# Moving the steps of a software-pipelined attention loop, and unpacing its scatters

**Profile.** How to read it: one execution, slowest core, us unless ns; L and a number is a source line. 1 busy time by engine, 2 the same in 40 slices (tenths; PEclk the granted TensorE clock), 3 DMA queues, 4 the chain that set the end, 5 groups by cost and what they waited for, 6 DMA issues and landing times. The chain is left out here.

```text
span 3011.5 us, 51327 instructions
## 1 busy us (share of the span) xinstructions
PE 2538.0 (84%) x17745; PEld 1725.0 (57%) x17918; DVE 1798.7 (60%) x5704; ACT 1370.1 (45%) x2419; POOL 923.6 (31%) x863
## 2 busy tenths in 40 slices
PE   3788888888899759999999954788888888888897
PEld 2455555555565448888888842344454554554444
DVE  3667777777767344444444434767666676667651
ACT  2455555555455423333333311455555555555553
POOL 2425544455434210000000013444333333434400
PEclk7899889999999879999999976799999999999998
DMA  4665566556653466776776743444444333344420
GB/s 127 189 191 161 185 212 193 179 179 191 207 147 119 139 227 237 253 260 235 255 260 234 255 144 105 128 118 132 127 133 130 113 113 113 113 119 128 119 72 15
DMA packets 261846, 493.73 MB, mean 164 GB/s; under 512 B 25608, under 2 KB 192904, under 8 KB 251656
## 3 DMA queue, kind: packets, MB, share of 16 engines
q1 hardware_dynamic: 243736, 437.07, 46.7%
q0 software_dynamic: 17904, 54.02, 5.2%
HBM read 301.48 MB, written 188.35 MB: 163 GB/s over the span
## 5 line engine op out<-in xcount | busy, mean ns | idle before, releaser
L625 ACT ACTIVATE a_pr<-a_bank 128x512 f32<-128x512 f32 (+1 forms) x1152 | 640.4, 574 | 562.2 <-PE a_bank L991 309.2
L879 DVE CUSTOM_DVE_ANT_0 a_junk<-a_bank,a_smask 128x256 bf16<-128x256 f32 (+3 forms) x1536 | 656.6, 464 | 383.1 <-PE a_bank L1088 377.2
L1088 PE MATMUL a_bank<-a_kst,a_qst 96*128 96x256 bf16 (+3 forms) x2048 | 458.8, 298 | 142.4 <-DVE a_nmax L879 58.2
L1114 PE MATMUL a_bank<-a_qst,a_kst 98*128 98x256 bf16 (+3 forms) x2048 | 445.4, 291 | 41.1 <-ACT a_pr L625 37.7
L1132 PE MATMUL a_bank<-a_pr,a_va 128*32 128x256 f32 (+3 forms) x4096 | 360.9, 428 | 50.1 <-ACT a_pr L625 43.0
L1088 PEld LDWEIGHTS a_bank<-a_kst,a_qst 96*128 96x128 bf16 x2048 | 169.4, 101 | 393.2 <-DVE a_nmax L879 126.0
L1389 PE MATMUL e_bank<-e_xh,e_w 128*128 128x512 f32 x1248 | 390.9, 394 | 1.4 <-DVE e_xl L1370 1.4
L991 PE MATMUL a_bank<-a_mask,a_identb 128*128 128x128 bf16 (+2 forms) x979 | 287.1, 293 | 0.0
L1114 PEld LDWEIGHTS a_bank<-a_qst,a_kst 98*128 98x128 bf16 x2048 | 181.1, 101 | 166.5 <-ACT a_pr L625 95.6
L1389 PEld LDWEIGHTS e_bank<-e_xh,e_w 128*128 128x128 f32 x1248 | 229.4, 189 | 48.8 <-DVE e_xl L1370 1.8
L1389 PE MATMUL e_bank<-e_xl,e_w 128*128 128x512 f32 x624 | 246.2, 395 | 0.0
(11 more groups left out here) (171 smaller groups left out, 4615.6 us busy)
## 6 DMA issues: line engine op xcount, KB each, us to landing
e_w<-ws_dram SPq DMA_DIRECT2D x39, 2048.0 KB, 9.4
a_parts_dram<-a_parts SPq DMA_DIRECT2D x224, 256.0 KB, 3.6
a_qst<-a_parts_dram SPq DMA_DIRECT2D x128, 384.0 KB, 7.5
a_kst<-a_parts_dram SPq DMA_DIRECT2D x128, 384.0 KB, 8.9
e_w<-ws_dram SPq DMA_DIRECT2D x39, 1024.0 KB, 6.1
a_parts_dram<-a_parts SPq DMA_DIRECT2D x32, 768.0 KB
ws_dram<-a_ws SPq DMA_DIRECT2D x24, 1024.0 KB
e_xg<-xs SPq DMA_DIRECT2D x39, 512.0 KB, 6.7
```

Of the source, the lines that this page charges most:

```text
L625: nc.scalar.activation(pr[b][:, h:h + per, :], TB_[at % 2][:, 0:per * w].rearrange("p (h w) -> p h w", h=per), ACT.Exp, scale=scale).then_ ...
L879: last = nc.vector.tensor_tensor_reduce(junk[:, at % 2, j * w:(j + 1) * w], SB_[at % 2][:, j * w:(j + 1) * w], smask[:, T - w:T], scale=-1 ...
L1088: last = nc.tensor.matmul(out[:, j * w:(j + 1) * w], q[0:ROWS, hh, qb * P:(qb + 1) * P], k[0:ROWS, hh, k0:k0 + w], start=not whole or j == ...
L1114: nc.tensor.matmul(out[:, j * w:(j + 1) * w], k[0:AUG, hh, b * P:(b + 1) * P], q[0:AUG, hh, q0:q0 + w], start=(j == 0), stop=False, skip_g ...
```

**Starting point.**

- median of 3 runs: 3008.32 us (3006.61 to 3009.61)
- profiled execution, own time: 3013.24 us
- its span: 3011.5 us
- TensorE matmul busy: 2538.0 us, 84%
- TensorE weight load: 1725.0 us, 57%
- VectorE busy: 1798.7 us, 60%
- ScalarE busy: 1370.1 us, 45%
- GpSimd busy: 923.6 us, 31%
- mean granted TensorE clock: 0.928
- stack load (a_kst) from issue to landing, median: 8.9 us

**Task.**

```python
x = L0_attn_x                                           # [16, 512, 256]
x = x + _L0_attn_ref(_layernorm(x), Wqkv, Wout)         # 16 heads of 16, rotary, window of 128
x = x + _L0_ffn_ref(_layernorm(x), ...)                 # router: top 2 of 8 experts, each a gated MLP (512)
x = x + _L1_attn_ref(_layernorm(x), ...)                # 16 heads of 16, xpos rotary, causal, biases
x = x + _L1_ffn_ref(_layernorm(x), weight)              # ternary weight, 256 x 256
```

**Modification.** Most positions in `turn` are new, for both loops. The eight scatters stand at 0.115 to 0.213 of a turn instead of 0.20 to 0.585, and no longer wait for the count of exponentials. In the mixed loop the gathers, mixes and statistics of a sequence move about 0.2 of a turn ahead, with larger distances between gather and mix, and the bias addition (shift) moves from 0.70 to 0.50. The steps back, out, add, stats2, turn2, last and final move ahead by 0.015 to 0.05, and the norm of the next sequence from 0.12 to 0.03. No tile, buffer, shape or arithmetic changes.

```diff
--- before.py
+++ after.py
@@ -148,7 +148,7 @@
         s, m, o = i + 1, i + 2, i - 1
         out = []
         if 0 <= i < B:
-            out += [(0.05, ("minus", i, 1, 0)), (0.19, ("minus", i, 1, 1))]
+            out += [(0.05, ("minus", i, 1, 0)), (0.205, ("minus", i, 1, 1))]
             main = main_steps(i)
             out += main
             done = {st[2]: pos for pos, st in main if st[0] == "PV" and st[3] == NT - 1}
@@ -157,57 +157,59 @@
                 if g < NG - 1:
                     out += [(done[g] + 0.035, ("flip", i, g)), (done[g] + 0.055, ("scale", i, g))]
         if 0 <= o < B:
-            out += [(0.02, ("flip", o, NG - 1)), (0.04, ("scale", o, NG - 1)), (0.08, ("back", o, 0)),
-                    (0.105, ("back", o, 1)), (0.13, ("out", o, 0)), (0.15, ("out", o, 1)), (0.155, ("add", o, 0)),
-                    (0.175, ("add", o, 1))]
-            out += [(0.185 + 0.015 * t, ("stats2", o, t)) for t in range(NT)] + [(0.235, ("aggr2", o))]
+            out += [(0.02, ("flip", o, NG - 1)), (0.04, ("scale", o, NG - 1)), (0.065, ("back", o, 0)),
+                    (0.08, ("back", o, 1)), (0.10, ("out", o, 0)), (0.12, ("out", o, 1)), (0.13, ("add", o, 0)),
+                    (0.145, ("add", o, 1))]
+            if routed:
+                out += [(0.16 + 0.02 * t, ("stats2", o, t)) for t in range(NT)] + [(0.235, ("aggr2", o))]
+            else:
+                out += [(0.155 + 0.015 * t, ("stats2", o, t)) for t in range(NT)] + [(0.21, ("aggr2", o))]
             if routed:
                 out += [(0.28 + 0.02 * t, ("norm2", o, t)) for t in range(NT)]
-                out += [(0.18, ("y", o)), (0.54, ("turn2", o, 0)), (0.56, ("turn2", o, 1)), (0.64, ("score", o)),
-                        (0.736, ("exp2", o)), (0.842, ("place", o))]
-                out += [(0.70 + 0.0142 * k, ("gates", o, k)) for k in range(20)]
+                out += [(0.15, ("y", o)), (0.50, ("turn2", o, 0)), (0.52, ("turn2", o, 1)), (0.58, ("score", o)),
+                        (0.66, ("exp2", o)), (0.79, ("place", o))]
+                out += [(0.615 + 0.0175 * k, ("gates", o, k)) for k in range(20)]
             else:
-                out += [(0.255 + 0.015 * t, ("norm2", o, t)) for t in range(NT)]
-                out += [(0.355, ("turn2", o, 0)), (0.37, ("turn2", o, 1)), (0.41, ("last", o, 0)), (0.42, ("last", o, 1)),
-                        (0.435, ("final", o, 0)), (0.445, ("final", o, 1)), (0.45, ("y", o))]
+                out += [(0.235 + 0.015 * t, ("norm2", o, t)) for t in range(NT)]
+                out += [(0.31, ("turn2", o, 0)), (0.325, ("turn2", o, 1)), (0.37, ("last", o, 0)), (0.385, ("last", o, 1)),
+                        (0.40, ("final", o, 0)), (0.415, ("final", o, 1)), (0.42, ("y", o))]
         if routed and 0 <= i - 2 < B:
-            out += [(0.20 + 0.055 * k, ("scatter", i - 2, k)) for k in range(2 * NT)]
+            out += [(0.115 + 0.014 * k, ("scatter", i - 2, k)) for k in range(2 * NT)]
         if routed:
-            for j, at in ((2 * i, 0.14), (2 * i + 1, 0.40)):
+            for j, at in ((2 * i, 0.06), (2 * i + 1, 0.40)):
                 if 0 <= j < NE * NW // WCOLS:
-                    out += [(at, ("fetch", j)), (at + 0.16, ("high", j)), (at + 0.17, ("rest", j)), (at + 0.20, ("keep", j))]
+                    out += [(at, ("fetch", j)), (at + 0.2, ("high", j)), (at + 0.21 + j % 2 * 0.02, ("rest", j)),
+                            (at + 0.24 + j % 2 * 0.05, ("keep", j))]
             if i == B:
                 out.append((0.03, ("pads",)))
         if 0 <= s < B:
             lo, hi = 0.03, 0.97
             out += [(lo + (hi - lo) * (k + 0.5) / NS, ("S", s, k // NSG, k % NSG)) for k in range(NS)]
-            out += [(0.01, ("v", s)), (0.035, ("vcopy", s, 0)), (0.055, ("vcopy", s, 1)), (0.575 if mixed else 0.505, ("minus", s, 0, 0)), (0.68, ("minus", s, 0, 1))]
-        for n, back in ((m, 1), (m + 1, 0)):
-            if not 0 <= n < B or n == m and m and not mixed:
-                continue
+            out += [(0.01, ("v", s)), (0.035, ("vcopy", s, 0)), (0.055, ("vcopy", s, 1)), (0.54, ("minus", s, 0, 0)), (0.68, ("minus", s, 0, 1))]
+        for n, at in ((m, -0.5),) * (m == 0) + ((m + 1, 0.55 if routed else 0.435),) * (0 <= m + 1 < B):
+            out.append((at, ("load", n)))
             if mixed:
-                steps = [(0.48, ("load", n)), (1.07, ("aggr", n))]
                 for t in range(NT):
-                    steps += [(0.60 + 0.02 * t, ("gather", n, 0, t)), (0.76 + 0.03 * t, ("mix", n, 0, t)),
-                              (0.78 + 0.03 * t, ("gather", n, 1, t)), (0.91 + 0.025 * t, ("mix", n, 1, t)),
-                              (1.0 + 0.015 * t, ("stats", n, t))]
+                    out += [(at - 0.165 + 0.025 * t, ("gather", n, 0, t)), (at + 0.125 + 0.02 * t, ("mix", n, 0, t)),
+                            (at + 0.135 + 0.025 * t, ("gather", n, 1, t)), (at + 0.285 + 0.02 * t, ("mix", n, 1, t)),
+                            (at + 0.365 + 0.02 * t, ("stats", n, t))]
+                out.append((at + 0.465, ("aggr", n)))
             else:
-                steps = [(0.55, ("load", n)), (0.88, ("aggr", n))] + [(0.80 + 0.02 * t, ("stats", n, t)) for t in range(NT)]
-            out += [(at - back, st) for at, st in steps if n == 0 and back or n and int(at) == back]
+                out += [(at + 0.25 + 0.02 * t, ("stats", n, t)) for t in range(NT)] + [(at + 0.33, ("aggr", n))]
         if biases and 0 <= m < B:
-            out.append((0.70, ("shift", m)))
+            out.append((0.50, ("shift", m)))
         if biases and m == 0:
             out.append((0.22, ("bias",)))
         if mixed and s == 0:
             out.append((0.0, ("quantise",)))
         if 0 <= m < B:
-            out += [(0.12 + 0.015 * t if mixed else 0.125 + 0.015 * t, ("norm", m, t)) for t in range(NT)]
-            out += [(0.205, ("turn", m, 0)), (0.22, ("turn", m, 1))]
+            out += [(0.03 + 0.02 * t, ("norm", m, t)) for t in range(NT)]
+            out += [(0.18 if mixed else 0.20, ("turn", m, 0)), (0.195 if mixed else 0.215, ("turn", m, 1))]
             for a in range(2):
-                p = 0.265 + 0.19 * a if mixed else 0.27 + 0.13 * a
+                p = 0.24 + 0.19 * a if mixed else 0.27 + 0.13 * a
                 out += [(p, ("project", m, a)), (p + 0.04, ("rope", m, a, 0)), (p + 0.065, ("rope", m, a, 1)),
                         (p + 0.15, ("part", m, a, 0)), (p + 0.21, ("part", m, a, 1)), (p + 0.27, ("store", m, a))]
-            out += [(0.735 + 0.04 * g, ("stack", m, g)) for g in range(NG - 1)] + [(1.0, ("stack", m, NG - 1))]
+            out += [(0.70 + 0.04 * g, ("stack", m, g)) for g in range(NG - 1)] + [(1.0, ("stack", m, NG - 1))]
         return out
 
     order = []
@@ -216,7 +218,6 @@
     bank_use = counted([st for st in order if not (st[0] in ("turn", "out", "turn2", "last") and st[2])],
                        ("v", "turn", "project", "out", "turn2", "score", "last"))
     flip_use = counted([st for st in order if st[0] != "minus" or st[3]], ("flip", "back", "minus"))
-    exps_before = {st: sum(other[0] == "T" for other in order[:n]) for n, st in enumerate(order) if st[0] == "scatter"}
 
     ctx = ExitStack()
     with ctx:
@@ -501,7 +502,6 @@
                         pool.wait_ge(padded, 16 * NE)
                     if r + 3 < B:
                         pool.wait_ge(stack_loaded[(r + 3) % 2][NG - 1], 32 * ((r + 3) // 2 + 1))
-                    pool.wait_ge(exp_done, exps_before[st])
                     pool.indirect_dma_start(
                         xs, bass.IndirectOffsetOnAxis(ap=row[r % 2][:, k, t:t + 1], axis=0),
                         rn[r % 2][:, t, :], None).then_inc(scattered[r % 2], 16)
```

**Effect.** New time over old: 1.0256, so slower.

The changed kernel takes 3080.21 us (median of 8 runs, 3076.63 to 3094.94) against 3005.03 us (8 runs, 3000.64 to 3009.61): a ratio of 1.0256, 95% interval 1.0239 to 1.0273, so about 75 us slower. The forecast was 2997 us. The profiled execution spans 3073.8 us with a mean granted clock of 0.920, where it was 3011.5 us and 0.928.

A forecast was written before the change was run, and what follows sets the result against it. TensorE was taken as the nearest limit in both attention loops. From 3008 us, 24 us less in the mixed loop and 14 us more in the routed loop gave 2998; the forecast was 2997 us, between 2962 and 3038.

The forecast's parts named there:

- TensorE is the nearest limit, and reordering can win only part of its 9 us of idle time a turn: Both attention loops: TensorE busy 256.7 (routed) and 260.9 (mixed) of 300 us, leaving about 9 us a turn to win from.
- The waits of GpSimd for exponentials go away, and GpSimd isn't the limit: Routed loop: GpSimd's waits for exponentials, 16.06 us before one scatter, disappear, but GpSimd does not limit the loop.
- The scatters start when the last stack load lands and end some 10 us later: Routed loop: eight scatters ahead of aggr2 start near 652 us, at 1.1 us and a gap each, and end near 662.
- So norm2 comes 2 us later on ScalarE, half hidden: 14 us: Routed loop: norm2 some 2 us later, about half hidden behind the projection; 1 us in 14 turns, some 14 us more.
- the slower case of about 3040 us: Late norm2 holds ScalarE 2 to 3 us each routed turn and mixes collide with other GpSimd work; slower: chance 0.37.
- The mixed loop gains 1.5 us a turn, 24 us: Mixed loop: earlier gathers and bias addition free about 7 us of VectorE per turn; 1.5 us in 16 turns, about 24 us less.
- The tighter spacing of back, out, turn2 and last takes some back, within the 1.5 us: Mixed loop: closer spacing of these steps costs some time, already included in the estimated gain of 1.5 us per turn.

**Why the prediction was wrong.**

**The main cause.** In the routed loop, the eight scatters stand together in GpSimd's list and are issued 1.27 us apart. While they are, TensorE's results reach their consumers up to 7 us late (82 of 933 increments over 2 us, none of 969 before). With the new order of the first quarter of a turn this falls on the chain from the transposes through two copies to the projection: TensorE stands idle there in two or three gaps of 0.8 to 3.0 us, or in one of 5.4 us, and then works at half clock for 6.8 us. That quarter of the turn takes 27.08 us instead of 18.49 us. With the scatters spread again and all else changed, the kernel takes 3026.8 us instead of 3080.2 us, so 53 of the 75 us depend on the burst. It isn't the burst alone: put into the kernel before it costs 16 us, and with the burst kept and the front of the turn (norm, back, out and what follows them) put back the changed kernel takes 3017.7 us. By the four combinations of the burst and all other edits, 39.2 us of the routed loop are lost only where both are in, and the other edits alone make that loop 12.5 us shorter. The mixed loop, which has no scatters, loses another 31.5 us, of which 9.6 us come back while its pipeline fills.

**"TensorE is the nearest limit, and reordering can win only part of its 9 us of idle time a turn."** No run tests this limit, since nothing came near it. What the forecast lacked is the other side: new idle time has no such bound, and it costs twice here, since the clock falls after it. TensorE's idle time in a routed turn went from 8.8 to 10.7 us, and the time at the lower clock from 8.5 to 13.0 us (ten turns each; 6.5 us at the lower clock in another execution of the same old routed loop). Half speed for 4.5 us more costs up to 2.2 us, an estimate, which with the 1.9 us of idle time covers the 3.4 us by which the turn grew.

**"The waits of GpSimd for exponentials go away, and GpSimd isn't the limit."** The wait went, 16.06 us before one scatter. But the scatters' new places and the missing wait were judged only by what they cost GpSimd and its next step. That was the step that failed: the forecast has no term for what eight scatters in a row do to the other engines, and they hold up TensorE's results by up to 7 us. With the old places alone put back the changed kernel took 3032.4 us, with places and wait put back 3026.8 us, so the places carry nearly all of it.

**"The scatters start when the last stack load lands and end some 10 us later."** Right: they started at 603.30, released by that load, and ended at 613.24.

**"So norm2 comes 2 us later on ScalarE, half hidden: 14 us."** Wrong in mechanism. In the changed kernel GpSimd was idle 4.15 us before aggr2, waiting for VectorE, and norm2 waited 1.9 us a turn for it (17.0 us in 9 waits between 300 and 900 us) where it had waited 2.8 us before (25.4 us in 9). VectorE itself was late, behind copies of TensorE's results. Only with the burst in the kernel before did norm2 wait longer, 4.23 us in one turn. The 14 us for the routed loop were 39 us, for another reason; the slower case of about 3040 us rested on the same step.

**"The mixed loop gains 1.5 us a turn, 24 us."** Wrong by sign for the whole change: that loop takes 1077.2 us instead of 1045.7. The part named in the forecast, gathers, mixes and bias addition moved ahead, was right in sign and much too large: alone in the kernel before it gave 8 us (2997.1 against 3005.2), and only 1.5 us of that in the whole loop (1044.2 us), 0.1 us a turn; some 7 us came while the pipeline filled. The wait of 4.39 us for gathered rows did go away, but the forecast took it for granted that the slow mix would go too. The bias addition moved with the mixes, and GpSimd's other additions lie there too, so two mixes take 2.01 and 2.66 us where 0.48 would do. The Trainium skill, "SBUF — State Buffer", section "SBUF: two separate sides", says that VectorE and GpSimd share one pair of ports, held by one of them for a whole instruction; the rows agree, with mixes that end just after the GpSimd addition that overlaps them (2346.46 after 2346.18, 2350.14 after 2349.85). Which of the two is recorded as starting first does not tell which one waits: the second of these mixes starts 0.24 us before its addition, and is held up all the same.

**"The tighter spacing of back, out, turn2 and last takes some back, within the 1.5 us."** Mis-sized. TensorE waits 1.5 us a turn at the second back transpose, since the copy before it now queues behind norm on ScalarE. With the front of the turn put back the mixed loop takes 1063.6 us, 13.6 us less. The other 17.9 us, 1.1 us a turn, aren't attributed by a run: neither the moved mixes alone (1044.2 us for the loop) nor the front gives them. In the changed kernel the part from 0.53 to 0.78 takes 1.0 us more than with the moved mixes alone; two slow mixes stand there one after the other before row maxima that TensorE waits for, 2.48 and 2.12 us. The projections and rotary steps moved ahead at the same time and shift GpSimd's additions against the mixes; that they turn the gain into a loss is argued, not shown. Putting the old middle back into the changed kernel did not settle it, since there norm waits for its own statistics (3169.5 us).

**What stays open.** Why TensorE's increments are late during a burst of indirect transfers, when ScalarE's and VectorE's are on time, is not settled: the matmul ends are modelled, so a matmul held up inside TensorE and an increment held up behind it look the same here. Why the old front takes the hold-up better is read from the gaps of the traces, and no run moves norm, back or out one at a time. A burst of plain transfers was not tried.

**What to carry to other kernels.**

In an in-order list a step's place also spaces it from its neighbours: before several moves are made at once, ask of steps that are brought together, and of every wait that is removed, what lay between them and who used it, and time the moves one by one, since here one edit cost 16 us alone, the others made the routed loop 12.5 us shorter alone, and together they made it 39 us longer. Keep indirect scatters of GpSimd apart from each other by other work, above all where TensorE feeds a chain of dependent copies. A step moved ahead of the step that feeds it stops its whole engine: the kernel with norm placed before its own statistics took 89 us more.

**What the runs showed of the hardware.**

- During eight indirect scatters of 128 rows of 1 KB, issued 1.27 us apart, TensorE's semaphore increments came up to 7.1 us (7.95 us in another kernel) after the recorded end of the matmul, with a median of 0.014 us otherwise; those of ScalarE and VectorE stayed within 0.01 us. With the same scatters interleaved with other work the latest was 1.5 us, and 3.7 us where they did not wait for the exponentials either.
- A VectorE operation with two SBUF inputs that takes 0.48 us alone took 1.41 to 3.01 us beside GpSimd additions of 1.3 to 2.4 us. Each of the 70 slow ones between 2000 and 2800 us in three kernels ended 0.28 or 0.29 us after an addition, also where it was recorded as starting up to 0.45 us before it.
- In the changed kernel two or three idle gaps of 0.8 to 3.0 us close together, or one of 5.4 us, were followed by 6.8 us at a granted share of 0.50 in each of eleven turns. Between 300 and 1000 us it spent 130.7 us at that level and the kernel before 92.2 us; another execution of each loop gave 122.0 and 71.7 us.
